# The output scatter of an expert layer adds in memory, and POOL makes its own row numbers

## Chip, core and metric

The kernel runs on one core of a Trainium2 chip. The metric is the device time of one execution in microseconds, as the median of several runs; a profiled execution gives the trace that is read here.

## What is computed

`x` is (1250, 768) float32. It goes through a graph part (layer norm, an encoder, three attention convolutions over 40000 edges, an output product), and then through this part, which the change touches:

```python
Bb, s, d = x.shape                       # x: layer norm of the result so far
xf = x.reshape(-1, d)                    # 1250 rows of 768
k = S * CAPACITY                         # 1250 * 2
scores = softmax(xf @ gate_weight.T).T   # 8 experts x 1250 rows
vals, idx = top_k(scores.reshape(-1), k) # 2500 (expert, row) pairs over all experts
gate = zeros((E * S,)).at[idx].add(vals).reshape(E, S)
h = gelu(einsum('sd,edh->esh', xf, w1) + b1)     # 768 -> 384
out = einsum('esh,ehd->esd', h, w2) + b2         # 384 -> 768
y = einsum('es,esd->sd', gate, out)
```

The result is `x + y`. Only the 2500 chosen pairs have a gate that is not zero, so an expert's products are needed for its chosen rows alone.

## The kernel before, in words

The program runs stages one after the other: counting the edges, the encoder, the projections, attention, `mix` (up to 1220 us of the span), and last `experts` (L1342), which is all that the change touches.

`experts` first normalises the rows, stores them to `xn_dram`, turns them, and makes the gate scores. VectorE then finds the 2500th largest score in rounds with TensorE (L1735 to L1765) and has `taken`, 1.0 where row and expert are chosen. From it VectorE works out a place for each chosen pair (L1778 to L1796): `cum` counts the chosen of an expert over the row groups, `grans` is the number of 128-row tiles of an expert (`each_tile` loads it into a register of each engine as its trip count), `base` the first tile of each expert, and `slot` the place of each pair; a pair that is not chosen gets slot 0 and, after the subtraction of 1, no place. Ten rounds (L1807 to L1824) spread row numbers and gates to their places by one-hot products. At the end `idx` (128 x 36, a column for each tile) has the row numbers and `gates` the gates. A place that no pair fills keeps the number 4096, which is beyond the 1250 rows, so that an indirect DMA leaves that row out. In the same rounds `x + gate * b2` is made, and SP stores it to `out_dram` (L1519 to L1522); the expert tiles add to it there.

The loop goes over the tiles of expert 0, then of expert 1 and so on, each tile with 128 places. In this run there are 24 tiles: 3, 3, 3, 4, 3, 2, 3 and 3 for the eight experts. The tile body differs for the first tile of an expert (`first`). Each engine runs its own program in order:

- **TensorE** (L2005): `first_product(n)` (L1977, 18 products of 384 columns), `turn(n + 1)` (L1968, six transposes of the gathered rows `xg`), `second_product(n - 1)` (L1993, 18 products into `f2`, two buffers), `turn_pre(n)` (L1986).
- **ScalarE** (L1656): copies the first product to `pre`, makes the high part of the turned rows (`high`, L1648), gelu, and in the first tile of experts 1 to 6 the high parts of the next expert's two weights (`split_w1`, `split_w2`).
- **VectorE** (L1870): `low(n + 1)` (L1840, low part of the turned rows), `aim_x(n + 2)` (L1832, copies a column of `idx` into `ix`), the hidden parts `hid_hi` and `hid_lo`, `add(n - 1)` (L1848: `yo = f2 * gate + yg`), `aim_y(n)` (L1836, copies a column into `iy`), and in such first tiles the low parts of the next weights (L1859, L1867).
- **POOL** (GpSimd, L1614) issues the indirect DMAs: `gather_x` (L1567) brings 128 rows of `xn_dram` into `xg`, `gather_y` (L1574) brings the same tile's rows of `out_dram` into `yg`, `scatter_y` (L1590) writes `yo` back to them, and `aim` (L1583) copies a column into `iz` for the scatter. `xg`, `yg`, `yo`, `ix`, `iy` and `iz` have one buffer each.
- **SP** loads the next weights once the ones before have been split (L1507).

What orders the work around the change are POOL's program and its semaphores. In an ordinary tile POOL issues `gather_y(n)`, `scatter_y(n - 1)`, `gather_x(n + 3)` and then does `aim(n)`; a tile is given to one expert and has no row twice, so the gather of tile n may go ahead of the scatter of tile n - 1. In an expert's first tile the rows can be those of the last tile, so the order is `scatter_y(n - 1)`, `gather_x(n + 3)`, `gather_y(n)` after a wait for all scatters (`put`), `aim(n)`. `aim(n)` waits for the scatters before it (`put`, n * 16), because it overwrites `iz`; `add(n)` waits for `iz_made`, n + 1, and so for that scatter too, which has read `yo` by then. `gather_x` waits for `ix_made`, which VectorE raises behind `low` of the tile before. Before each indirect DMA stands `hold` (L1559), a tiny POOL product with a semaphore of its own.

Of the kernel before, what the change touches and what calls it, by code (L numbers as in the profile page):

```python
# [4 lines left out]
ALU = mybir.AluOpType  # L5
# [9 lines left out]
N = 1250  # L15
# [1326 lines left out]
def experts(nc, sem, ident, y, stats, gw_dram, w1_dram, b1_dram, w2_dram, b2_dram, out_dram, xn_dram):  # L1342

    with ExitStack() as ctx:
        sb = lambda name, shape, dt: ctx.enter_context(nc.sbuf_tensor(name, shape, dt))
        with ExitStack() as late:
# [9 lines left out]
            with ExitStack() as lists:  # L1356

                sb3 = lambda name, shape, dt: lists.enter_context(nc.sbuf_tensor(name, shape, dt))
                slot = sb3("ex_slot", [P, NT, EX], F32)
                slot_i = sb3("ex_slot_i", [P, NT, EX], I32)  # L1360
                part_i = sb3("ex_part_i", [P, 2, NT, EX], I32)
                part = sb3("ex_part", [P, 2, NT, EX], F32)
                gate_b = sb3("ex_gate_b", [P, 3, NT, EX], BF16)
                left = sb3("ex_left", [P, NT, EX], F32)
                listed = sb3("ex_listed", [TT, 5, SL], F32)
                sum_i = sb3("ex_sum_i", [TT, SL], F32)
                sum_g = sb3("ex_sum_g", [TT, SL], F32)
                lo1h = sb3("ex_lo1h", [P, 2, EX, TT], BF16)
                hi1h = sb3("ex_hi1h", [P, EX, SL], BF16)
                rows = sb3("ex_rows", [P, 2, EX, 5, SL], BF16)  # L1370
# [4 lines left out]
            yg = sb2("ex_yg", [TT, D], F32)  # L1375
# [36 lines left out]
        iy = sb("ex_iy", [TT, 1], I32)  # L1412
# [91 lines left out]
        with nc.Block() as block:  # L1504
# [23 lines left out]
            def _(pool):  # L1528
# [38 lines left out]
                def gather_x(n, h):  # L1567

                    pool.wait_ge(ix_made, n + 1)
# [3 lines left out]

                def gather_y(n, h, first):  # L1574

                    if first:
                        pool.wait_ge(put, n * 16)
                    pool.wait_ge(iy_made, n + 1)
                    hold(h)
                    pool.indirect_dma_start(yg[:, :], None, out_dram[:, :], rows_at(iy), bounds_check=N - 1,  # L1580
                                            oob_is_err=False).then_inc(yg_in, 16)
# [8 lines left out]
                def scatter_y(n, h):  # L1590

                    pool.wait_ge(iz_made, n + 1)
                    pool.wait_ge(y_added, n + 3)
                    hold(h)
                    pool.indirect_dma_start(out_dram[:, :], rows_at(iz), yo[:, :], None, bounds_check=N - 1,
                                            oob_is_err=False).then_inc(put, 16)
# [6 lines left out]
                pool.memset(yg[:, :], 0.0).then_inc(numbered, 1)  # L1603
                pool.wait_ge(numbered, 15)
                gather_x(0, 0)
                pool.wait_ge(stored, PARTED * NT)
                gather_y(0, 1, False)
                aim(0, 0)
                gather_x(1, 2)
                gather_x(2, 3)  # L1610
# [3 lines left out]
                def tile(n, first):  # L1614
                    if first:
                        scatter_y(n - 1, n * 4 + 1)
                        gather_x(n + AHEAD, n * 4 + 2)
                        gather_y(n, n * 4 + 3, True)
                    else:
                        gather_y(n, n * 4 + 1, False)  # L1620
                        scatter_y(n - 1, n * 4 + 2)
                        gather_x(n + AHEAD, n * 4 + 3)
                    aim(n, n * 4 + 4)

                for e in range(EX):
                    each_tile(pool, e, done, lambda n, first: gather_x(AHEAD, 4) if first and e == 0 else tile(n, first))
                n = pool.snap(done, min_val=EX * LEAST_TILES, max_val=MOST_TILES)
                scatter_y(n - 1, n * 4 + 1)
                pool.wait_ge(put, n * 16)
                pool.wait_ge(yg_in, n * 16)  # L1630
                pool.wait_ge(xg_in, n * 16 + 16 * AHEAD)
                hold(n * 4 + 2)
# [64 lines left out]
            def _(dve):  # L1697
# [88 lines left out]
                for e in range(EX):  # L1786
# [3 lines left out]
                                       cum[:, 0:NT, :], ALU.add))  # L1790
                step(dve.tensor_tensor(slot[:, :, :], slot[:, :, :], base_n[:, :].unsqueeze(1).broadcast_to([P, NT, EX]), ALU.add))
                step(dve.tensor_tensor(slot[:, :, :], slot[:, :, :], taken[:, :, :], ALU.mult))
# [34 lines left out]
                dve.tensor_tensor(sum_i[:, :], listed[:, 0, :], listed[:, 1, :], ALU.add)  # L1827
# [3 lines left out]

                def aim_x(n):  # L1832

                    dve.tensor_copy(ix[:, :], idx[:, bass.ds(n, 1)]).then_inc(ix_made, 1)

                def aim_y(n):  # L1836

                    dve.tensor_copy(iy[:, :], idx[:, bass.ds(n, 1)]).then_inc(iy_made, 1)
# [9 lines left out]
                def add(n):  # L1848
                    dve.wait_ge(f2_full, n + 1)
                    dve.wait_ge(yg_in, n * 16 + 16)  # L1850
                    dve.wait_ge(iz_made, n + 1)
                    dve.scalar_tensor_tensor(out=yo.rearrange("p (a c) -> p a c", a=2), in0=f2[:, bass.ds(n % 2, 1), :, 0:384].rearrange("p o a n -> p (o a) n"),  # L1852
                                             scalar=gates[:, bass.ds(n, 1)], in1=yg.rearrange("p (a c) -> p a c", a=2),
                                             op0=ALU.mult, op1=ALU.add).then_inc(y_added, 1)
# [15 lines left out]
                def tile(n, e, first):  # L1870
                    low(n + 1)
                    aim_x(n + 2)
# [8 lines left out]
                    if not (first and e == 0):  # L1881
                        add(n - 1)
                        aim_y(n)
# [7 lines left out]
                aim_x(0)  # L1891
                aim_y(0)
                low(0)
                aim_x(1)
# [5 lines left out]
                dve.wait_ge(xturned, n + 2)  # L1900
                aim_x(n + 2)
# [190 lines left out]
```

## Time and profile before

| | us |
|---|---|
| median of 3 runs | 1653.04 |
| lowest and highest | 1648.76, 1653.55 |
| the profiled execution | 1653.93 |
| its span in the trace | 1652.2 |
| PE busy over the span | 1362.9 (82%) |
| VectorE (DVE) busy | 1104.1 (67%) |
| ScalarE (ACT) busy | 466.5 (28%) |
| POOL busy | 180.4 (11%) |

Times in the trace are counted from the start of the span. The span is what lies between the first and the last instruction; the profiled execution's own time is 1.7 us more. PE is TensorE's products, PEld its weight loads, DVE VectorE, ACT ScalarE; a "q" behind an engine means its sequencer. L1595 is line 1595 of the kernel. The granted clock is TensorE's, as a share of full speed. The share of the whole span says little here, for the stages have different limits; the stage of the experts lies from 1220 us to the end.

### The profile page before, as it was taken

How to read it: one execution, taken by the hardware profiler on the slowest of the kernel's cores; microseconds unless marked ns; L12 is line 12 of the kernel's file. 1: busy time of each engine (PE TensorE's matmuls, PEld its weight loads, DVE VectorE, ACT ScalarE, POOL GpSimd, SP SyncE). 2: the span in 40 equal slices, each digit the busy share in tenths (PEclk: the TensorE clock that was granted, in tenths of full speed). 3: DMA queues.
4: the chain of work that ended last, by engine and by line, in shares of the span. 5: the costliest groups of instructions: out<-in, count | busy, mean ns of one | idle time of the engine just before them, and what ended most of it. 6: DMA issues, size and time to landing. Idle time of an engine off the chain costs nothing. (4 is left out here: it accounts for less than half of the span.)

```text
span 1652.2 us, 22127 instructions
## 1 busy us (share of the span) xinstructions
PE 1362.9 (82%) x7252; PEld 1209.4 (73%) x7253; DVE 1104.1 (67%) x2084; ACT 466.5 (28%) x836; POOL 180.4 (11%) x288
## 2 busy tenths in 40 slices
PE   1878998769999799999999977999956156888875
PEld 1335565349999799999989967999953145788775
DVE  6787777559999699989989944333324785444542
ACT  2011111131121255555545524222103100333321
POOL 3000001010000000000000000000001301344443
PEclk9557999769999899999999987999976555999987
DMA  7001222655437368412232228222122312345531
GB/s 206 9 22 49 84 89 68 177 147 144 142 118 217 88 143 215 108 55 78 83 93 83 62 63 225 70 57 57 29 85 70 112 35 88 131 152 168 178 127 63
DMA packets 82491, 173.01 MB, mean 105 GB/s; under 512 B 16270, under 2 KB 45194, under 8 KB 80906
## 3 DMA queue, kind: packets, MB, share of 16 engines
q1 hardware_dynamic: 56274, 112.21, 23.6%
q10 hardware_dynamic: 20132, 36.64, 8.2%
q0 software_dynamic: 6000, 23.05, 4.3%
q8 instruction: 50, 0.82, 0.2%
q14 instruction: 35, 0.29, 0.1%
HBM read 128.32 MB, written 49.99 MB: 108 GB/s over the span
## 5 line engine op out<-in xcount | busy, mean ns | idle before, releaser
L1155 PE MATMUL at_acc<-at_h,at_q 125*125 125x193 f32 x2400 | 398.1, 330 | 14.3 <-DVE at_q L1104 10.4
L1155 PEld LDWEIGHTS at_acc<-at_h,at_q 125*125 125x125 f32 x2400 | 397.5, 190 | 14.8 <-issue 10.6
L1038 ACT ACTIVATE at_e<-at_e,src_score 125x1250 f32<-125x1250 f32 x120 | 160.5, 1339 | 155.9 <-DVE at_e L1092 155.7
L1104 DVE SCALAR_TENSOR_TENSOR at_q<-at_e,at_cntt 125x1250 f32<-125x1250 f32 x120 | 174.7, 1456 | 7.9 <-ACT at_e L1038 7.9
L409 PE MATMUL ps_c<-b1h,a1h 125*128 x476 | 148.8, 456 | 33.4 <-DVE b1h L593 29.3
L898 DVE CUSTOM_DVE_ANT_0 pj_junk<-as_bc,far 125x1250 bf16<-125x1250 f32 x120 | 166.9, 1460 | 9.2 <-PEq L698 9.2
L409 PEld LDWEIGHTS ps_c<-b1h,a1h 125*128 x476 | 53.5, 117 | 113.4 <-issue 91.2
L1092 DVE SCALAR_TENSOR_TENSOR at_e<-at_d_first,src_score 125x1250 f32<-125x1250 f32 x60 | 90.8, 1516 | 14.6 <-PEq L787 14.6
L593 DVE TENSOR_TENSOR b1h<-cols_q,col_t 125x1252 f16 x119 | 95.9, 806 | 0.0
L1531 POOL MEMSET ex_xt_hi<- 128x24 f32 x1 | 0.1, 119 | 848.6 <-POOLq L1202 848.6
L1092 DVE SCALAR_TENSOR_TENSOR at_e<-at_d_second,src_score 125x1250 f32<-125x1250 f32 x60 | 90.9, 1515 | 0.0
L1268 DVE TENSOR_TENSOR mx_y<-mx_acc,mx_bout 125x768 f32<-125x768 f32 x10 | 9.6, 958 | 119.2 <-PE mx_acc L1313 119.2
L591 DVE TENSOR_TENSOR a1h<-cells_q,near_t 125x512 f16 x119 | 54.3, 456 | 51.1 <-PE ps_c L409 46.4
L1313 PE MATMUL mx_acc<-mx_w_first,mx_emb_hi 128*125 128x384 f32 x400 | 87.3, 340 | 1.1 <-DVE mx_y L1268 1.1
L1235 ACT ACTIVATE mx_r<-mx_tp,mx_bias 128x125 f32<-128x125 f32 x180 | 47.2, 421 | 124.8 <-PE mx_tp L1299 124.8
L1313 PEld LDWEIGHTS mx_acc<-mx_w_first,mx_emb_hi 128*125 128x125 f32 x400 | 70.6, 185 | 1.4 <-issue 1.4
L1313 PE MATMUL mx_acc<-mx_w_rest,mx_emb_hi 128*125 128x384 f32 x320 | 69.6, 339 | 0.0
L1852 DVE SCALAR_TENSOR_TENSOR ex_yo<-ln_turn,ex_gates,ex_yg 128x768 f32<-128x768 f32 x24 | 24.4, 1017 | 67.3 <-DMA ex_yg<-out_dram,ex_iy 45.1
L507 ACT ACTIVATE cnt_sb<-ps_c 128x313 f32<-128x313 f32 x40 | 17.3, 433 | 183.4 <-PEq L414 183.4
L936 PE MATMUL pj_hp<-enc_w_hi,x_hi 128*125 128x384 f32 x240 | 62.6, 342 | 5.8 <-PEq L918 5.8
L135 PE MATMUL ln_turn<-ident,ln_xn 125*128 125x125 f32 x120 | 28.5, 420 | 43.3 <-DVE ln_xn L127 43.3
L1652 ACT ACTIVATE ex_xg_hi<-ex_ps 128x384 fp32r<-128x384 f32 x50 | 21.8, 489 | 146.8 <-PE ex_ps L1974 146.8
(299 smaller groups left out, 2512.6 us busy)
## 6 DMA issues: line engine op xcount, KB each, us to landing
ex_w<-in_w_dram SPq DMA_DIRECT2D x16, 1152.0 KB, 6.6
h_dram<-pj_ht ACTq DMA_DIRECT2D x30, 337.8 KB
agg_dram<-at_agg SPq DMA_DIRECT2D x12, 840.0 KB
mx_a_in<-agg_dram ACTq DMA_DIRECT2D x30, 336.0 KB
enc_w<-in_W_dram SPq DMA_DIRECT2D x24, 384.0 KB, 4.1
at_h<-h_dram ACTq DMA_DIRECT2D x2, 3377.5 KB
as_bc<-as_dram SPq DMA_DIRECT2D x12, 546.9 KB
at_d_first<-dd_dram SPq DMA_DIRECT2D x6, 1093.8 KB
```

What stands on the lines that cost most here:

```text
L135: last = pe.transpose(turn[:, k, c // 3, (c % 3) * P:(c % 3 + 1) * P], xn[:, k, c * 128:(c + 1) * 128], ident[0:P, 0:P])
L409: last = pe.matmul(ps_c[:, k, 0:SW], a1h[:, bass.ds(n % 2, 1), :, q].rearrange("p o c -> p (o c)"), b1h[:, bass.ds(n % 2, 1), :, q].rearra ...
L591: dve.tensor_tensor(a1h[:, bass.ds(m % 2, 1), :, :].rearrange("p o c q -> p (o c) q"), cells_q[:, :, :], near_t[:, k, bass.ds(g, 1), :].br ...
L593: dve.tensor_tensor(b1h[:, bass.ds(m % 2, 1), :, :].rearrange("p o c q -> p (o c) q"), cols_q[:, :, :], col_t[:, bass.ds(g, 1), :].broadca ...
L898: dve.tensor_tensor_reduce(out=junk[:, j % 2, :], in0=as_bc[:, h % 2, :], in1=far[:, j, :], scale=1.0, scalar=-3e38, op0=ALU.add, op1=ALU.max,
L936: last = pe.matmul(hp[:, t % 2, k, 0:2 * C], x_part[:, c, ts], w_part[:, c, k * 2 * C:(k + 1) * 2 * C], start=(c == 0 and x_part is x1_hi ...
L1038: act.activation(e[:, T % EB, :], e[:, T % EB, :], ACT.Exp, bias=src_score2[:, l, i, h:h + 1]).then_inc(e_made, 1)
L1092: dve.scalar_tensor_tensor(out=e[:, T % EB, :], in0=d_bc[n % 2][:, 0, :], scalar=src_score[:, l, i, h:h + 1], in1=d_bc[n % 2][:, 1, :], op ...
L1104: dve.scalar_tensor_tensor(out=q[:, T % QB, :], in0=e[:, T % EB, :], scalar=1.0, in1=cntt[:, i, :], op0=ALU.min, op1=ALU.mult).then_inc(q_ ...
L1155: last = pe.matmul(acc[:, bank(n, b), o * CH:(o + 1) * CH], q[:, T % QB, j * P:(j + 1) * P], h_sb[:, (l * NT + i) * H + h, :], start=(i == ...
L1235: last = act.activation(r[:, a + c, :], tp[:, n, c * P:(c + 1) * P], ACT.Relu, bias=bias[:, a + c:a + c + 1])
L1313: last = pe.matmul(acc[:, o, 0:384], e_part[:, k, c, 0:P], weights(part, c)[:, o * 384:(o + 1) * 384], start=(c == 0 and e_part is emb_hi ...
```

## The change

POOL copies a column of `idx` into `ix` itself, once TensorE has turned the tile before (`xturned`), and VectorE's `aim_x` and `aim_y` are gone, with `iy`, `yg` and `gather_y`. The scatter has `compute_op=ALU.add` and so adds `yo` to the rows in memory; `add(n)` only multiplies by the gate. POOL's program is the same for every tile now: `scatter_y(n - 1)`, `gather_x(n + 3)`, `aim(n)`. The wait for SP's stores of `out_dram` (`stored`) stands behind the first three `gather_x`.

Such a scatter gets a valid row in all of its 128 places. So the places that stayed empty in an expert's last tile are given to rows that this expert did not choose (with gate 0), by `spare` and `room` in the making of `slot`; and if a column is empty altogether, `empty` fills it with the row numbers of the column before.

```diff
+                empty = sb3("ex_empty", [TT, SL], F32)
+                spare = sb3("ex_spare", [P, NT, EX], F32)
+                room = sb3("ex_room", [P, EX], F32)
...
-            yg = sb2("ex_yg", [TT, D], F32)
...
                 def gather_x(n, h):
 
+                    if not (isinstance(n, int) and n == 0):
+                        pool.wait_ge(xturned, n)
+                        hold(h)
+                        h = h + 1
+                    pool.tensor_tensor(ix[:, :], idx[:, bass.ds(n, 1)], zero[:, :], ALU.add).then_inc(ix_made, 1)
                     pool.wait_ge(ix_made, n + 1)
                     hold(h)
                     pool.indirect_dma_start(xg[:, :], None, xn_dram[:, :], rows_at(ix), bounds_check=N - 1,
                                             oob_is_err=False).then_inc(xg_in, 16)
 
-                def gather_y(n, h, first):
-
-                    if first:
-                        pool.wait_ge(put, n * 16)
-                    pool.wait_ge(iy_made, n + 1)
-                    hold(h)
-                    pool.indirect_dma_start(yg[:, :], None, out_dram[:, :], rows_at(iy), bounds_check=N - 1,
-                                            oob_is_err=False).then_inc(yg_in, 16)
...
-                    pool.indirect_dma_start(out_dram[:, :], rows_at(iz), yo[:, :], None, bounds_check=N - 1,
-                                            oob_is_err=False).then_inc(put, 16)
+                    pool.indirect_dma_start(out_dram[:, :], rows_at(iz), yo[:, :], None, compute_op=ALU.add, bounds_check=N - 1,
+                                            oob_is_err=True).then_inc(put, 16)
...
                 pool.memset(xg[:, :], 0.0).then_inc(numbered, 1)
-                pool.memset(yg[:, :], 0.0).then_inc(numbered, 1)
-                pool.wait_ge(numbered, 15)
+                pool.wait_ge(numbered, 14)
                 gather_x(0, 0)
+                aim(0, 1)
+                gather_x(1, 1)
+                gather_x(2, 3)
                 pool.wait_ge(stored, PARTED * NT)
-                gather_y(0, 1, False)
-                aim(0, 0)
-                gather_x(1, 2)
-                gather_x(2, 3)
...
                 def tile(n, first):
-                    if first:
-                        scatter_y(n - 1, n * 4 + 1)
-                        gather_x(n + AHEAD, n * 4 + 2)
-                        gather_y(n, n * 4 + 3, True)
-                    else:
-                        gather_y(n, n * 4 + 1, False)
-                        scatter_y(n - 1, n * 4 + 2)
-                        gather_x(n + AHEAD, n * 4 + 3)
-                    aim(n, n * 4 + 4)
+                    scatter_y(n - 1, n * 4 + 3)
+                    gather_x(n + AHEAD, n * 4 + 4)
+                    aim(n, n * 4 + 6)
...
                 step(dve.tensor_tensor(slot[:, :, :], misc[0:P, 0:NT * EX].rearrange("p (t e) -> p t e", e=EX),
                                        cum[:, 0:NT, :], ALU.add))
+                step(dve.tensor_tensor(spare[:, :, :], node_f[:, :].unsqueeze(2).broadcast_to([P, NT, EX]), slot[:, :, :], ALU.subtract))
+                dve.tensor_scalar(room[:, :], grans_f[:, :], float(TT), None, ALU.mult)
+                step(dve.tensor_tensor(spare[:, :, :], spare[:, :, :], cum[:, NT, :].unsqueeze(1).broadcast_to([P, NT, EX]), ALU.add))
+                step(dve.tensor_tensor(slot[:, :, :], slot[:, :, :], spare[:, :, :], ALU.subtract))
+                step(dve.tensor_tensor(slot[:, :, :], slot[:, :, :], taken[:, :, :], ALU.mult))
+                step(dve.tensor_tensor(slot[:, :, :], slot[:, :, :], spare[:, :, :], ALU.add))
+                step(dve.tensor_tensor(spare[:, :, :], slot[:, :, :], room[:, :].unsqueeze(1).broadcast_to([P, NT, EX]), ALU.is_lt))
                 step(dve.tensor_tensor(slot[:, :, :], slot[:, :, :], base_n[:, :].unsqueeze(1).broadcast_to([P, NT, EX]), ALU.add))
-                step(dve.tensor_tensor(slot[:, :, :], slot[:, :, :], taken[:, :, :], ALU.mult))
+                step(dve.tensor_tensor(slot[:, :, :], slot[:, :, :], spare[:, :, :], ALU.mult))
...
-                dve.tensor_tensor(sum_i[:, :], listed[:, 0, :], listed[:, 1, :], ALU.add)
+                step(dve.tensor_tensor(sum_i[:, :], listed[:, 0, :], listed[:, 1, :], ALU.add))
+                step(dve.tensor_scalar(empty[:, :], sum_i[:, :], 0.0, None, ALU.is_equal))
+                step(dve.tensor_tensor(empty[:, 1:SL], empty[:, 1:SL], sum_i[:, 0:SL - 1], ALU.mult))
+                step(dve.tensor_tensor(sum_i[:, 1:SL], sum_i[:, 1:SL], empty[:, 1:SL], ALU.add))
...
                 def add(n):
                     dve.wait_ge(f2_full, n + 1)
-                    dve.wait_ge(yg_in, n * 16 + 16)
                     dve.wait_ge(iz_made, n + 1)
-                    dve.scalar_tensor_tensor(out=yo.rearrange("p (a c) -> p a c", a=2), in0=f2[:, bass.ds(n % 2, 1), :, 0:384].rearrange("p o a n -> p (o a) n"),
-                                             scalar=gates[:, bass.ds(n, 1)], in1=yg.rearrange("p (a c) -> p a c", a=2),
-                                             op0=ALU.mult, op1=ALU.add).then_inc(y_added, 1)
+                    dve.tensor_scalar(yo.rearrange("p (a c) -> p a c", a=2), f2[:, bass.ds(n % 2, 1), :, 0:384].rearrange("p o a n -> p (o a) n"),
+                                      gates[:, bass.ds(n, 1)], None, ALU.mult).then_inc(y_added, 1)
...
                 def tile(n, e, first):
                     low(n + 1)
-                    aim_x(n + 2)
...
                     if not (first and e == 0):
                         add(n - 1)
-                        aim_y(n)
...
-                aim_x(0)
-                aim_y(0)
                 low(0)
-                aim_x(1)
...
-                dve.wait_ge(xturned, n + 2)
-                aim_x(n + 2)
                 add(n - 1)
```

## Rows read from the trace of the kernel before

**Rows 1.** Windows by stage: each engine's busy us (instructions), granted clock, DMA share, GB/s.

```profile
1220.00:1387.00 167.00, 76.58 (x316) 56.49 (x316) 118.19 (x453) 21.22 (x31) 22.96 (x26) 0.55 0.29 87
1387.00:1652.00 265.00, 200.50 (x1092) 190.36 (x1092) 109.21 (x248) 80.35 (x159) 109.91 (x200) 0.88 0.40 133
```

**Rows 2.** Waits, 1384 to 1652: who waited for whom, total us, times, longest.

```profile
DVE ex_yo L1852 <- DMA ex_yg<-out_dram,ex_iy: 45.1, 7, 7.5
PE ex_ps L1974 <- DMA ex_xg<-xn_dram,ex_ix: 43.3, 20, 7.6
PE ex_ps L1981 <- DVE ex_xg_lo L1844: 8.5, 8, 2.1
```

**Rows 3.** Chain of waits, 1476 to 1652: start us, us, what.

```profile
1487.12 3.49 DMA out_dram<-ex_yo,ex_iz
...
1491.50 1.03 DVE ex_yo L1852
...
1493.46 7.09 DMA out_dram<-ex_yo,ex_iz
...
1501.53 4.33 DMA ex_yg<-out_dram,ex_iy
...
1508.06 0.59 POOL ex_yg L1580
...
1509.48 3.55 DMA out_dram<-ex_yo,ex_iz
...
1642.36 2.96 DMA out_dram<-ex_yo,ex_iz
```

**Rows 4.** Timeline around the first scatters: start us, us, engine, line, operation.

```profile
1415.87 1.01 DVE L1852 SCALAR_TENSOR_TENSOR ex_yo<-ln_turn,ex_gates,ex_yg 128x768 f32<-128x768 f32 x1
...
1433.66 1.41 POOL L1595 DMA_INDIRECT out_dram<-ex_yo,ex_iz  x1 [0.38 <-issue]
```

**Rows 5.** Timeline of PE: transposes of x rows, in brackets the idle time before.

```profile
1409.70 0.88 PE L1974 MATMUL ex_ps<-ident,ex_xg 128*128 128x128 f32 x6 [0.41 <-DMA ex_xg<-xn_dram,ex_ix]
...
1522.91 0.87 PE L1974 MATMUL ex_ps<-ident,ex_xg 128*128 128x128 f32 x6 [0.46 <-DMA ex_xg<-xn_dram,ex_ix]
...
1530.84 0.87 PE L1974 MATMUL ex_ps<-ident,ex_xg 128*128 128x128 f32 x6 [0.45 <-DMA ex_xg<-xn_dram,ex_ix]
```

**Rows 6.** Landings in the loop: x gathers, y gathers, scatters, the first loaded scatter.

```profile
DMA to landing us min/median/max: 2.1/4.0/6.6
...
DMA to landing us min/median/max: 3.0/3.9/4.7
...
DMA to landing us min/median/max: 2.9/3.6/7.5
...
DMA to landing us min/median/max: 6.2/6.2/6.2
```

**Rows 7.** Timeline of VectorE: the pass nearest to the new one; steps of the lists.

```profile
1236.60 0.67 DVE L127 TENSOR_SCALAR ln_xn<-x,ln_mv,ln_rs 125x768 f32<-125x768 f32 x1
...
1340.22 0.24 DVE L1791 TENSOR_TENSOR ex_slot<-ex_slot,ex_base_n 125x80 f32<-125x80 f32 x1
1340.50 0.24 DVE L1792 TENSOR_TENSOR ex_slot<-ex_slot,ex_taken 125x80 f32<-125x80 f32 x1
...
1386.78 0.20 DVE L1827 TENSOR_TENSOR ex_sum_i<-ex_listed 128x36 f32<-128x36 f32 x1
```

**Rows 8.** DMA view: GB/s in 40 slices of 1449 to 1454; issues of weights, 1384 to 1652.

```profile
GB/s 0 0 0 98 295 147 98 98 98 49 295 344 492 393 393 295 99 295 295 492 344 442 393 393 344 98 0 98 147 98 197 147 49 98 393 295 393 393 344 295
...
ex_w<-in_w_dram SPq DMA_DIRECT2D x10, 1152.0 KB, 6.9
```

**Rows 9.** Timeline of POOL, from the finished list to the first gather.

```profile
1387.46 0.74 POOL L1602 MEMSET ex_xg<- 128x768 f32 x1 [91.16 <-DVE ex_idx L1830]
1388.14 0.74 POOL L1603 MEMSET ex_yg<- 128x768 f32 x1
...
1389.80 1.21 POOL L1571 DMA_INDIRECT ex_xg<-xn_dram,ex_ix  x1 [0.66 <-POOL ex_junk L1562]
```

More of the change, by code:

```diff
@@ L1411, in experts @@
         ix = sb("ex_ix", [TT, 1], I32)
-        iy = sb("ex_iy", [TT, 1], I32)
         iz = sb("ex_iz", [TT, 1], I32)
@@ L1614, in tile @@
                 def tile(n, first):
-                    if first:
-                        scatter_y(n - 1, n * 4 + 1)
-                        gather_x(n + AHEAD, n * 4 + 2)
-                        gather_y(n, n * 4 + 3, True)
-                    else:
-                        gather_y(n, n * 4 + 1, False)
-                        scatter_y(n - 1, n * 4 + 2)
-                        gather_x(n + AHEAD, n * 4 + 3)
-                    aim(n, n * 4 + 4)
+                    scatter_y(n - 1, n * 4 + 3)
+                    gather_x(n + AHEAD, n * 4 + 4)
+                    aim(n, n * 4 + 6)
                 for e in range(EX):
-                    each_tile(pool, e, done, lambda n, first: gather_x(AHEAD, 4) if first and e == 0 else tile(n, first))
+                    each_tile(pool, e, done, lambda n, first: gather_x(AHEAD, 5) if first and e == 0 else tile(n, first))
                 n = pool.snap(done, min_val=EX * LEAST_TILES, max_val=MOST_TILES)
-                scatter_y(n - 1, n * 4 + 1)
+                scatter_y(n - 1, n * 4 + 3)
                 pool.wait_ge(put, n * 16)
-                pool.wait_ge(yg_in, n * 16)
                 pool.wait_ge(xg_in, n * 16 + 16 * AHEAD)
-                hold(n * 4 + 2)
+                hold(n * 4 + 4)
             @block.scalar
@@ L1830, in _ @@
                 dve.tensor_scalar(idx[:, :], sum_i[:, :], float(NOBODY), None, ALU.add).then_inc(seated, 1)
[L1832 to L1838, printed above, removed]
                 def low(n):
```

## The prediction, made before the changed kernel was run

> **What bounds the kernel now.** I read the windows by stage first, then the waits of the last stage, then the chain of waits through it, then the instructions around the indirect DMAs. By stage [rows 1] the change can touch only the last 432 of 1652.2 us: the ranking and list building (167 us; the edit adds to it) and the expert loop (265 us). In the loop PE is busy 200.5 of 265 us at a granted clock of 0.88, so the loop is near PE's own work but not at it. The waits [rows 2] say what stands between: PE waited 43.3 us for gathered x rows and 8.5 us for their low part; VectorE waited 45.1 us for gathered output rows. The chain [rows 3] shows the ring behind it. It goes scatter landed, the next tile's numbers copied (iz), the add into yo, the next scatter, and so on through every tile; between two scatters stands a y gather either as 1.4 us of POOL's time ahead of the scatter (1508.06 to 1509.48, ordinary tile) or with its full 4.33 us (1501.53, first tile of an expert, where it must also wait for x's row numbers, which VectorE makes only after it has split the next weights).
>
> The 24 tiles are 3, 3, 3, 4, 3, 2, 3, 3 per expert. From scatter 2 (1433.66) to the last, scatter 23 (1642.36) are 21 intervals, 208.7 us: 9.9 us each. An ordinary one has 7.9 us, the one across an expert's first tile about 16 (1493.46 to 1509.48) [rows 3, 4].
>
> **What the rings cost after the change.** PE's own ring: two transposes of x stand 7.93 us apart with 0.45 us of waiting [rows 5], so 7.5 us a tile at full clock. The x gather's ring: now POOL copies the number itself once PE has transposed the tile before. Transposes 0.9 us, then hold, copy, hold and the gap before issue, about 1.2 us by the same kinds in the trace, then 4.0 us to landing [rows 6]: 6.1 us, under 7.5. It sits behind the scatter on POOL; the scatter takes 1.03 us there and the add before it ends about 1 us before the transposes do, so I cost it at nothing, with PE's first product of 3.1 us as its cover. Its wait for the transposes also stands ahead of iz; they end some 3.2 us before the second product that the add needs, so this too is hidden. If that cover went, each us late would be a us per tile.
>
> The scatter's ring: from one landing to the next issue are 0.89 us (1490.61 to the add at 1491.50: POOL notices, holds, copies iz), the add 1.02, and 0.94 to the issue at 1493.46 [rows 3]: 2.85 us. So it is **2.85 + L**, L being the time from issue to landing. The add becomes a multiply by a scalar column, PSUM to SBUF. No such form stands in the trace at this size; the nearest are the add itself at 1.02 and a two-scalar pass SBUF to SBUF at 0.67 [rows 7]. It still reads PSUM, so I take 1.02; the other end would shorten 24 intervals by 0.35, 8 us.
>
> **L is the unknown.** A plain scatter lands after 3.5 to 3.7 us in ordinary tiles, a y gather of the same rows after a median of 3.9 [rows 3, 6]. The accumulating form must fetch the 128 output rows (393 KB) as well. Lower end: 3.5, if that costs nothing. Upper end, if the fetch runs whole before the write: a gather and a scatter in series, 3.9 + 3.6 less one issue of 1.03, so 6.5; nothing excludes still more, if rows are taken one after the other. In between: the engines' second read lasts about 1.0 us, since busy slices move 390 GB/s or so [rows 8], and reading memory adds the 0.3 us by which a gather is longer than a scatter. 3.55 + 1.0 + 0.3 gives **4.9**, and I take that as nearest, because in the trace the three indirect DMAs of a tile overlap freely rather than queue. By the Trainium skill (Collectives: The Full Stack, the bandwidth ceiling) the add in the DMA engine is itself free and costs a second source read on the same ring; the trace of before has no such DMA to agree or not, and that rule would make L about 4.6 and the time about 1620.
>
> The loads of weights make L longer. Five scatters are issued just before SP's loads of the expert after next (two of 1152 KB [rows 8]); they took 6.2 to 7.5 us, mean 6.8, 3.3 more than the others [rows 6]. That stays, with 3.3 more on top of L.
>
> **The sum.** Ahead of the loop: six more dependent steps on 125x80 tiles, 0.28 us each by their starts (1340.22 to 1340.50), and one overlapped, 1.8 us; in the list three more steps and one that is no longer overlapped, about 0.2 each, 0.8 us [rows 7]. All are on the path, since POOL waited for the list [rows 9]. POOL loses one memset of 0.7 us and gains the copy with its waits, 0.4. So the first gather is issued at 1389.80 + 2.6 - 0.7 + 0.4 = 1392.1, 2.3 later. Up to the first add all is PE's path and only the 0.41 us wait at 1409.70 [rows 5] goes, so this add moves from 1415.87 to 1417.8 [rows 4] and ends at 1418.8; the scatter follows 0.94 later, no longer behind a y gather: 1419.7. Then 23 intervals:
>
> 1419.7 + 23 x (2.85 + L) + 5 x 3.3 + L = 1501.8 + 24 L is the last landing.
>
> With L = 4.9 that is 1619.4, against 1645.3 now (1642.36 plus 2.96) [rows 3]: **25.9 us less**. Check against PE: an expert of three tiles takes 3 x 7.75 + 3.3 = 26.6 us in this ring and 22.5 + 0.9 in PE's (0.9 is PE's wait for VectorE across a first tile, 8.5 us in 8 waits [rows 2]); the two experts without loads take 7.75 a tile against 7.5. So the scatter's ring sets the end, barely. The profiled execution took 1653.93 us (span 1652.2 and 1.7 around it): 1653.9 - 25.9 = 1628.0. It lies 0.9 over the median of the runs, so I predict **1627**. The 51 small copies that leave VectorE (0.14 us each) and the y gathers' 9 MB are worth nothing by themselves: VectorE is busy 109 of 265 us [rows 1].
>
> **The rivals.** Plus or minus 0.3% is 5 us here, and 24 us of time go with each us of L; all but the last are about L and its place.
> - A, the forecast: L from 4.4 to 5.75. 1615 to 1647. 0.50, faster.
> - B, the accumulate is nearly free (L under 4.4) and PE's ring binds: 21 intervals of 7.5 plus six times 0.9, and so about 1609; with L at 4.2 about 1611. For it: the overlap of DMAs in ordinary tiles; against: a second read must take something. 0.20, faster.
> - C, slower: the scatter's landing becomes a wait that is longer than both DMAs that it replaces. Its place is the add's wait for iz, its price 24 us for each us of L, and it decides from L = 6.0, where 1501.8 + 24 L meets 1645.3; L = 6.5 gives 1666, L = 8 gives 1702. For it: the scatter already ends half of the chain of the last stage, and all of its latency lies in the open; the upper bound by rows is 6.5, and POOL may take longer to write the DMA out. Against: the overlap above. 0.18. In the Trainium skill (DMA: Bandwidth & Descriptors, two DMAs through the same engine are not ordered) read-modify-write packets of one queue were seen to read before the one ahead had written, so they overlap; no run here shows it, and it speaks against rows taken one by one.
> - D, no change: L within 5.75 to 6.15. 0.06.
> - E, the x gather takes the place of the y gather: it now fetches 128 valid rows in every tile and is issued at the scatter's heels, in the weights' loads too, where it took up to 6.6 us [rows 6]. If it lands 1 us after PE is ready in ordinary tiles and 3 in loaded ones, 16 + 15 us come onto PE's ring of B, 1640: faster still, 0.06.
>
> That gives faster 0.75, same 0.06, slower 0.19. The range reaches from B (1609) to L = 6.4 (1663) in C, which leaves out about 2 in 10: the upper part of C and a little below.
>
> **What would show it.** The landing of the scatter at its line, 4.9 us in ordinary tiles and about 8 in the five loaded ones; scatters 7.7 to 7.8 us apart, 11 across a loaded first tile; no y gather; VectorE's wait for iz the largest in the loop, PE's wait for x rows below 15 us; the first gather some 2.3 us later. L at or over 6 would break the forecast, and so would an x gather whose issue lies over 2.5 us after the transposes.

## The result, and the profile after

The changed kernel takes **1643.39 us** (median of 13 runs, 1640.33 to 1646.43), the kernel before 1654.16 in 13 runs beside them. The ratio is 0.9937 with a 95% interval of 0.9929 to 0.9945: 10.4 us faster by the ratio, where 26 had been forecast. The profiled execution took 1640.33 us, its span 1638.4; it is the fastest of the 13, 3.1 us below their median.

The windows of the changed kernel, for the two stages of [rows 1]:

```profile
1220.00:1387.00 167.00, 76.46 (x316) 56.48 (x316) 118.60 (x453) 21.21 (x31) 22.65 (x23) 0.54 0.28 87
1387.00:1638.40 251.40, 189.62 (x1092) 180.31 (x1092) 106.26 (x201) 80.37 (x159) 103.38 (x204) 0.92 0.52 126
```

The loop's window is 13.6 us shorter. PE does the same 1092 products in 189.6 us where it took 200.5, at a granted clock of 0.92 for 0.88, so it still stands idle for 62 of 251 us. The waits of that stage say for what:

```profile
POOL ex_junk L1563 <- DMA out_dram<-ex_yo,ex_iz: 56.7, 24, 4.1
...
DVE ex_yo L1841 <- POOL ex_iz L1585: 48.9, 22, 7.2
...
PE ex_ps L1955 <- DMA ex_xg<-xn_dram,ex_ix: 34.0, 18, 7.9
```

VectorE's 45.1 us of waiting for output rows [rows 2] has become 48.9 us of waiting for `iz`, which POOL can only write when the scatter has landed. PE still waits for x rows, 34.0 us for 43.3. The chain of waits shows the ring, here two scatters of ordinary tiles and one with loads of weights behind it:

```profile
1425.09 5.57 DMA out_dram<-ex_yo,ex_iz
...
1430.82 0.10 POOL ex_junk L1563
1430.99 0.16 POOL ex_iz L1585
...
1431.52 1.03 DVE ex_yo L1841
...
1432.73 0.33 POOL ex_junk L1563
...
1433.51 8.56 DMA out_dram<-ex_yo,ex_iz
...
1444.89 5.45 DMA out_dram<-ex_yo,ex_iz
```

From a landing (1425.09 + 5.57 = 1430.66) to the next issue (1433.51) are 2.85 us; the landing itself took 5.57, and 8.56 where the weights are loaded. All landings, scatters first, then x gathers; for before see [rows 6]:

```profile
DMA to landing us min/median/max: 5.3/5.7/8.7
...
DMA to landing us min/median/max: 2.7/4.3/6.7
```

The gain lies in one kind of tile alone. Between the first and the last issue of a scatter are 211.3 us, where the kernel before has 223.1. The seven intervals across an expert's first tile went from 106.1 us in sum to 74.7, 31.4 less. The sixteen others went from 7.3 us in the mean to 8.5, which gives 19.6 us back: in those tiles the y gather had been hidden, and the adding scatter is not.

The timeline of POOL shows that a scatter also occupies the engine for longer, 1.59 us for 1.03, and that the x gather is issued 2.85 us after it:

```profile
1390.43 1.23 POOL L1577 DMA_INDIRECT ex_xg<-xn_dram,ex_ix  x1 [0.67 <-POOL ex_junk L1563]
...
1425.09 1.59 POOL L1592 DMA_INDIRECT out_dram<-ex_yo,ex_iz  x1 [0.61 <-PE ex_ps L1955]
...
1427.94 1.14 POOL L1577 DMA_INDIRECT ex_xg<-xn_dram,ex_ix  x1 [0.54 <-issue]
```

The timeline of VectorE where the lists are made, for [rows 7]:

```profile
1338.45 0.24 DVE L1777 TENSOR_TENSOR ex_slot<-ex_ps,ex_cum 125x80 f32<-125x80 f32 x1
...
1341.01 0.20 DVE L1788 TENSOR_SCALAR ex_slot_i<-ex_slot 125x80 int32<-125x80 f32 x1
...
1387.00 0.20 DVE L1822 TENSOR_TENSOR ex_sum_i<-ex_listed 128x36 f32<-128x36 f32 x1
...
1388.26 0.17 DVE L1828 TENSOR_SCALAR ex_idx<-ex_sum_i 128x36 int32<-128x36 f32 x1
```

The forecast was 1501.8 + 24 L for the last landing, that is 1619.4. It came at 1633.5 (1628.15 + 5.35 in the chain). **The 14.1 us between them** are: the first scatter 2.8 us earlier (1416.9 for 1419.7), the rest of the ring as forecast (2.87 us in the mean of 23 intervals, for 2.85: +0.4), and 24 landings that sum to 150.7 us for a forecast of 24 x 4.9 + 5 x 3.3 = 134.1: +16.6. Nineteen took 5.65 us in the mean and five 8.67, for 4.9 and 8.2. (The terms are rounded. Of the 2.8 us at the start, 1.5 were there before the first changed instruction: 1338.45 for 1339.94.)

### The profile page after: what moved, and what is told of

It reads as the page before. It is cut to its first block and busy times, and to the rows that moved or that the text cites. A ratio compares the mean times of both kernels' runs of the same rounds, so it can differ in the third digit from the quotient of the medians.

```text
span 1638.4 us, 22059 instructions
## 1 busy us (share of the span) xinstructions
PE 1352.0 (83%) x7252; PEld 1198.6 (73%) x7253; DVE 1102.3 (67%) x2043; ACT 466.5 (28%) x836; POOL 173.9 (11%) x292
## 5 line engine op out<-in xcount | busy, mean ns | idle before, releaser
L1155 PE MATMUL at_acc<-at_h,at_q 125*125 125x193 f32 x2400 | 395.6, 329 | 14.3 <-DVE at_q L1104 10.4
L936 PE MATMUL pj_hp<-enc_w_lo,x_hi 128*125 128x384 f32 x240 | 62.2, 340 | 0.0
L936 PE MATMUL pj_hp<-enc_w_hi,x_lo 128*125 128x384 f32 x240 | 62.0, 340 | 0.0
```

The costliest lines, as they stand in the source:

```text
L936: last = pe.matmul(hp[:, t % 2, k, 0:2 * C], x_part[:, c, ts], w_part[:, c, k * 2 * C:(k + 1) * 2 * C], start=(c == 0 and x_part is x1_hi ...
L1155: last = pe.matmul(acc[:, bank(n, b), o * CH:(o + 1) * CH], q[:, T % QB, j * P:(j + 1) * P], h_sb[:, (l * NT + i) * H + h, :], start=(i == ...
```

## Experiments

Ratios are to the kernel before, in the same batch; the changed kernel stands at 0.9937, so 1% is 16.5 us between two of them. Each of the experiments' ratios has an interval of 0.1 to 0.3% to either side, so a difference of some 4 us between two of them is not clear of noise. "The ring" is what stands between two scatters' issues.

**x5, 1.02 us more between landing and scatter**, to see whether the ring is the path in every tile.

```diff
                 def add(n):
                     dve.wait_ge(f2_full, n + 1)
                     dve.wait_ge(iz_made, n + 1)
+                    dve.tensor_scalar(spent.rearrange("p (a c) -> p a c", a=2), f2[:, bass.ds(n % 2, 1), :, 0:384].rearrange("p o a n -> p (o a) n"),
+                                      gates[:, bass.ds(n, 1)], None, ALU.mult)
```

> The changed kernel with VectorE's product of 1.02 us before the scatter done twice (once into a tile that nobody reads). Ring theory: every us in the ring counts once a tile, so 23 to 24 times 1.0, 22 to 25 us over the changed kernel. Rival, the ring has slack against TensorE or the x gather: under 10 us more.

1668.6 us, ratio 1.0084 (1.006 to 1.0108): about 24 us above the changed kernel, 1.0 us for each of 24 tiles. Scatters lie 9.3 to 10.0 us apart in ordinary tiles (8.1 to 8.9 without the edit, 9.3 and 9.4 once each) and 12.5 to 13.0 across a loaded one (11.4 to 11.8). So time goes with the ring, one for one, as forecast.

**x4, VectorE no longer waits for the copy of `iz`** but for a signal that POOL raises as soon as the scatter has landed, ahead of `hold` and copy.

```diff
                     if not (isinstance(n, int) and n == 0):
                         pool.wait_ge(put, n * 16)
+                        pool.sem_inc(landed, 1)
                         hold(h)
...
-                    dve.wait_ge(iz_made, n + 1)
+                    dve.wait_ge(landed, n + 1)
```

> The changed kernel, but VectorE's product waits for a semaphore that POOL raises as soon as the scatter has landed, and no longer for the hold and the copy of the row numbers that POOL does next. Ring theory: 0.5 us less in each of 23 intervals, 11 to 12 us under the changed kernel, about 1632. Rival, TensorE or the x gather sets the pace: no more than 3 us less.

**1636.8 us**, ratio 0.9882 (0.9866 to 0.9899): 9 us below the changed kernel, where 11 to 12 had been expected, and the best of the kernels that compute the whole result. Its chain of waits:

```profile
1419.55 5.83 DMA out_dram<-ex_yo,ex_iz
...
1425.79 1.03 DVE ex_yo L1843
...
1427.78 0.20 POOL out_dram L1593
```

From the landing (1425.38) to the product are 0.41 us, where the changed kernel has 0.86 (1430.66 to 1431.52), and to the next issue (1427.78) 2.40 us. The interval less its landing fell from 2.87 us in the mean to 2.51, which over 23 intervals is 8.3 us, near the 9. It is 2.4 in most tiles and 3.2 to 3.4 in three of the five tiles behind a loaded one: there PE comes later than the ring.

**x1, the scatter writes and does not add**: the sum of the expert rows with what is in memory is left out.

```diff
-                    pool.indirect_dma_start(out_dram[:, :], rows_at(iz), yo[:, :], None, compute_op=ALU.add, bounds_check=N - 1,
+                    pool.indirect_dma_start(out_dram[:, :], rows_at(iz), yo[:, :], None, bounds_check=N - 1,
```

> The changed kernel with a plain scatter in place of the accumulating one (the sum with x in the output rows is left out). Ring theory (time between scatters is 2.85 us + landing, and TensorE's 7.5 us a tile is the floor): scatters land in 3.6 us as before, TensorE's ring takes over, 23 intervals of 7.5 us and six times 0.9 instead of 211 us, so 33 to 35 us under the changed kernel, about 1609. Rival, the x gather that now sits behind the scatter on POOL is what sets the pace: the scatters stay over 8 us apart and the time is within 12 us of the changed kernel's, over 1631.

1621.2 us, ratio 0.9804 (0.9781 to 0.9827): 22 us below the changed kernel, neither the 33 of my theory nor the little of the rival. What the adding costs stands in the page of both kernels. Its part on DMA queues has packets, MB, and the packets' time as a share of 16 engines' span. First the changed kernel, then x1:

```profile
q0 software_dynamic: 5616, 19.27, 5.8%
```

```profile
q0 software_dynamic: 4080, 19.27, 3.4%
```

The bytes are the same. The packets are 1536 more, 64 for each of 24 scatters, and their time is 0.058 x 16 x 1638.4 = 1520 us for 0.034 x 16 x 1616.7 = 879 us. The 641 us of difference are 1.7 us on each of 16 engines in each tile (1.6 to 1.75 with the rounding of the shares). The forecast had 1.3 for this and for memory. POOL besides issues the scatter 0.56 us more slowly. That the two lie in series is shown by the DMA view of one scatter each, 5.6 us from its issue in 40 slices (x1 from 1501.83, the changed kernel from 1510.66; the last slices of both belong to the x gather):

```profile
DMA  0000000000096939890000000000969646598843
```

```profile
DMA  0000000000000009907998596999999979905358
```

By the records of the single packets x1's scatter starts to move 1.61 us after its issue and is done at 2.75, in 64 packets of 6144 bytes that take 0.25 us each: 0.99 us on each of 16 engines. The adding one starts at 2.16 and is done at 4.93, in 128 packets of 3072 bytes that take 0.33 us each: 2.66 us on each engine. So 0.55 us are the later start and 1.67 the packets' time, 2.2 together. This scatter landed after 5.29 us; the last one of x1, in its chain of waits, after 3.08.

Why x1 stops at 22 us: the scatter's ring is no longer the path, PE is, and PE waits. Its transposes of x rows in the first loaded tile of x1:

```profile
1440.27 0.88 PE L1955 MATMUL ex_ps<-ident,ex_xg 128*128 128x128 f32 x6 [2.84 <-DMA ex_xg<-xn_dram,ex_ix]
```

In each of the five loaded tiles the x gather takes 6.7 to 7.2 us and PE waits 2.4 to 2.8; most other gathers of x1 land in 3.8 to 4.0 us (three took 4.5 to 5.7), and PE waits for hardly any of them. Only the tests with fewer loads can price this:

**x6, the changed kernel without the weight loads from expert 3 on; x10, the same with x1's plain scatter.** Experts 3 to 7 then compute with the weights of expert 2, so their own weights are left out of the result, and in x10 the sum with memory too.

```diff
-                with sp.Fori(3, EX) as e:
-                    load_weights(e)
+                for e in range(3, EX):
+                    sp.sem_inc(w1_in, 16)
+                    sp.sem_inc(w2_in, 16)
```

> The changed kernel without the weights' loads from expert 3 on (those experts work with the weights of expert 2: left out is the right weight). Ring theory: five scatters land in 5.6 instead of 8.7 us, and the five intervals of 11.5 become 8.5: 15 us under the changed kernel. Rival, the first tile of an expert is long because of VectorE's splitting of the weights: under 6 us less.

> x1's kernel (the scatter writes and does not add, so the sum of an output row with what is in memory is left out) without the weight loads from expert 3 on (their products use expert 2's weights). Theory: what kept x1 from going by TensorE's 7.2 us in every tile were the five tiles with loads (10.2 us, and about 1.5 us more in the tile behind, where TensorE waited for x rows); all tiles then take 7.2 to 7.4 us, 18 to 24 us below x1's ratio of 0.980, so 0.966 to 0.970. Rival: those tiles are long because VectorE splits the new weights in them, which it still does here: at most 10 us below x1, ratio 0.974 or more.

x6: 1632.6 us, ratio 0.9874 (0.985 to 0.9899): 10 us less, not 15. The landings of its scatters:

```profile
DMA to landing us min/median/max: 5.4/5.7/6.6
```

The long ones of 8.7 are gone. But the intervals that had 11.4 to 11.8 us still have 8.7 to 9.0, with landings of 5.9 to 6.1 instead of 5.65, and the ordinary ones are no shorter (8.3 to 8.7, and 9.6 and 9.2 after two of them). Nearly all of these 0.35 us are POOL's: in the first tiles of experts 1 to 6, in which the next weights are split, it takes 1.91 us to issue the scatter for 1.59, and x6 still has that. So the loads themselves are 2.7 us of a long landing (8.67 against 6.00), and the five landings gave back 13.4 us; the other 19 are 0.1 us longer each, for which the trace shows no reason.

x10: 1602.2 us, ratio 0.9677 (0.9657 to 0.9696), 19 us below its partner x1 and inside what was expected. From the first scatter (1418.5) to the last (1592.4) are 23 intervals of 7.56 us, and within them PE waits for x rows only three times, 0.3, 0.6 and, for the last gather, 1.1 us. In x1 they are 193.4 us (1415.3 to 1608.7). So PE's ring of 7.5 us is there when the x gather is not beside loads, and x1 loses 19.5 us to x10. Of these 13.4 stand in x1's trace as PE's wait for the x gather in the loaded tile. Another 4.7 are the clock behind that wait. In three of the five loaded tiles PE, having stood idle for 2.4 to 2.8 us, is granted half the clock for 3.4 us, and its second product takes 4.9 us for 3.4; behind the other two waits, of 2.8 us each, it stayed full, and x10 never has this in the loop. The stretch of that product in both, first x1:

```profile
1492.75:1497.53 4.78, 4.78 (x21) 4.75 (x20) 1.02 (x2) 0.88 (x2) 2.45 (x7) 0.64 0.48 157
```

```profile
1488.05:1491.28 3.23, 3.23 (x21) 3.20 (x20) 1.02 (x2) 0.99 (x3) 2.48 (x5) 1.00 0.33 121
```

So **the loads cost x1's kernel some 18 us**, 3.6 for each of five tiles. The rest is a wait of 1.4 us near the end, for an x gather beside no load (5.65 us for 4.12). The expectation had looked for a wait for x rows in the tile behind; there is none. VectorE's splitting of weights, which x10 still does, is not the cause.

**x2, the numbers for the x gather made by VectorE again** (as before the change), the rest as changed. Only what leaves POOL's program is shown; `aim_x` on VectorE is that of the kernel before.

```diff
                 def gather_x(n, h):

-                    if not (isinstance(n, int) and n == 0):
-                        pool.wait_ge(xturned, n)
-                        hold(h)
-                        h = h + 1
-                    pool.tensor_tensor(ix[:, :], idx[:, bass.ds(n, 1)], zero[:, :], ALU.add).then_inc(ix_made, 1)
                     pool.wait_ge(ix_made, n + 1)
```

> The accumulating scatter alone: VectorE makes the x gather's row numbers again, as before the change. Ring theory: nothing in the scatter's ring moves, because the x gather's wait for VectorE ends before the scatter has landed; 0 to 3 us over the changed kernel. Rival, POOL's own copy is what brought the gain: about 8 us or more over the changed kernel.

1654.95 us, ratio 0.9993 (0.9983 to 1.0002): the whole gain is gone. My theory gave it 3 us at most; the rival was right. The timeline of x2 in its first loaded tile, with POOL's two DMAs, VectorE's copy and PE's transposes:

```profile
1439.50 1.92 POOL L1587 DMA_INDIRECT out_dram<-ex_yo,ex_iz  x1 [0.45 <-issue]
...
1443.60 0.14 DVE L1827 COPY ex_ix<-ex_idx 128x1 int32 x1
...
1444.63 1.07 POOL L1572 DMA_INDIRECT ex_xg<-xn_dram,ex_ix  x1 [0.53 <-issue]
...
1451.54 0.88 PE L1959 MATMUL ex_ps<-ident,ex_xg 128*128 128x128 f32 x6 [4.41 <-DMA ex_xg<-xn_dram,ex_ix]
```

and PE's of the changed kernel in the same tile and the next:

```profile
1443.71 0.88 PE L1955 MATMUL ex_ps<-ident,ex_xg 128*128 128x128 f32 x6 [2.58 <-DMA ex_xg<-xn_dram,ex_ix]
...
1451.64 0.88 PE L1955 MATMUL ex_ps<-ident,ex_xg 128*128 128x128 f32 x6 [0.46 <-DMA ex_xg<-xn_dram,ex_ix]
```

In x2 VectorE splits the new weights first and copies the numbers at 1443.60, so the x gather leaves 5.1 us after the scatter instead of 3.7 (1433.51 to 1437.21 in the changed kernel), and PE waits 4.4 us instead of 2.6. The next interval is then PE's and has 10.1 to 10.5 us in x2, where the changed kernel has 8.3 to 9.4: 6.8 us in five tiles, of the 9.6 by which x2's loop is longer. The wait is not the whole of it. With each of the five the granted clock falls to half, and the second product takes 4.4 to 5.0 us for 3.4, 7.2 us in sum:

```profile
1452.20:1457.00 4.80, 4.80 (x21) 4.76 (x20) 1.08 (x3) 0.87 (x2) 1.73 (x4) 0.64 0.60 82
```

The changed kernel has four such products too (4.1 to 5.0 us), but there the scatter's ring is longer and all but hides them: the interval less the landing stays at 2.8 to 3.3 us.

**x9, x2 without the late loads**, to see whether the loss sits in those tiles alone. As in x6, the weights of experts 3 to 7 are left out of the result.

> x2's kernel (VectorE writes the x gather's numbers) without the weight loads from expert 3 on; experts 3 to 7 then compute with the weights of expert 2, so that is left out of the computation. Two-path theory: what x2 loses against the changed kernel (9.3 us) is lost where VectorE copies the numbers only after it has split the new weights and the gather then runs beside their loads; without the loads the late gather lands in time, and the kernel is within 4 us of x6 (ratio to before 0.987): 0.987 to 0.990. Rival: x2 loses in every tile, because the copy comes later on VectorE than on POOL whatever the loads do: 7 to 10 us above x6, ratio 0.991 to 0.994.

1635.4 us, ratio 0.9882 (0.9853 to 0.9911) against x6's 0.9874. The 9 us have shrunk to about 1, with some 6 to either side by the two intervals, and in the traces too (200.8 us from first to last scatter, 199.4 in x6). PE then waits 1.1 to 1.6 us in those tiles, and its clock stays full there. So POOL's own copy is worth something in the loaded tiles and at most little elsewhere.

**x3, the kernel before with POOL's own copy of the x numbers** (the lines that x2 takes out, put into the kernel before), and **x7, the kernel before with the filled lists** (the hunks of `spare`, `room` and `empty`).

> The kernel before with only the x row numbers copied by POOL; y gather and plain scatter stay. Ring theory: in the five loaded first tiles the y gather waits for the scatter's landing and not for the x gather, so nothing moves there; only in the first tiles of experts 6 and 7 is it issued some 2 us earlier: 3 to 5 us under the kernel before. Rival: the copy carries the change's whole gain, 9 us or more under the kernel before.

> The kernel before with only the lists filled up: the steps of slot and list that give each of the 128 places a row. Step theory: 1.7 + 0.8 us of dependent steps and 572 more rows to gather twice and write: 2.5 to 6 us over the kernel before. Rival, the fuller DMAs are themselves what cost the forecast gain: 10 us or more over it.

x3: 1657.3 us, ratio 1.0007 (0.9991 to 1.0023), nothing gained, against both theories. The intervals across a loaded first tile remain 15.7 to 16.6 us. There the full y gather still stands in the ring, as the timeline of POOL shows, with 16.2 us from scatter to scatter:

```profile
1497.01 1.42 POOL L1600 DMA_INDIRECT out_dram<-ex_yo,ex_iz  x1 [0.37 <-issue]
1500.32 1.04 POOL L1576 DMA_INDIRECT ex_xg<-xn_dram,ex_ix  x1 [0.40 <-issue]
1505.29 1.03 POOL L1585 DMA_INDIRECT ex_yg<-out_dram,ex_iy  x1 [0.54 <-issue]
...
1513.25 1.03 POOL L1600 DMA_INDIRECT out_dram<-ex_yo,ex_iz  x1 [0.16 <-issue]
```

x7: 1662.2 us, ratio 1.0038 (1.0019 to 1.0056), 6 us slower. The added passes account for 2.5; the other 4 probably go with the full rows in each gather and scatter. Its plain scatters of 128 valid rows land like those of before [rows 6], so fuller rows are not what makes the adding scatter slow:

```profile
DMA to landing us min/median/max: 3.1/3.7/7.4
```

**x8, x4 with the late loads spread over two tiles.** SyncE waits, besides, for the x rows of this tile ahead of w1 and for those of the next ahead of w2 (`n` is the number of tiles before expert e - 2).

```diff
                 def load_weights(e, n=None):
                     sp.wait_ge(w1_lo_made, e + 1)
+                    if n is not None:
+                        sp.wait_ge(xg_in, n * 16 + 16 * (AHEAD + 1))
...
                     sp.wait_ge(w2_lo_made, e + 1)
+                    if n is not None:
+                        sp.wait_ge(xg_in, n * 16 + 16 * (AHEAD + 2))
```

> x4's kernel, in which SyncE also holds back each late pair of weight loads: w1 goes out when the rows of x gathered in that tile have landed, w2 when those of the next tile have. Same bytes, spread over two tiles. Burst theory: the scatter and the x gather are long in a tile because both loads stand before them at once; then the scatter in the first tile lands after about 5.6 to 6.5 us instead of 8.8, and the x gather after 4.4 instead of 6.7; five tiles give back 1.5 to 2.2 us each: 7 to 11 us below x4's 1636.8, ratio to before 0.982 to 0.984. Rival: the bytes are paid for wherever they go, so the delay only moves into the next tile: within 3 us of x4, ratio 0.986 to 0.990.

1640.3 us, ratio 0.9903 (0.988 to 0.9925), some 3 us above x4 and within the noise of it: by the time, the rival. The scatters of x8:

```profile
DMA to landing us min/median/max: 5.5/6.1/8.2
```

The 8.8 us of x4's loaded tiles are gone, and most of the delay is spread: 6.2, 7.1 and 7.1 us in the first three tiles running, where x4 has 8.8, 5.6 and 5.9, the same sum. But the time alone misleads here. From scatter 2 to scatter 15, with four pairs of loads in between, x8 needs 115.3 us and x4 119.4: 4.0 less, of which 2.1 are in the landings and 1.9 come from PE, which is in time for the ring in every tile (its longest wait for x rows there is 2.2 us, 2.9 in x4). The next four intervals take 42.3 us in x8 and 36.8 in x4. There the held-back loads of expert 7 come too late: expert 5 has only two tiles, and ScalarE, with VectorE behind it, waits for the new weights, as the waits of x8 from 1563.5 to 1598 show:

```profile
ACT ex_w_hi L1645 <- DMA ex_w<-in_w_dram: 5.0, 1, 5.0
ACT ex_w_hi L1641 <- DMA ex_w<-in_w_dram: 4.8, 1, 4.8
```

So the run does not decide between the two. Spreading gained 1.0 us for each pair, less than the 1.5 to 2.2 of the burst theory but not nothing, and the edit lost more than that again by a stall of its own. What it is worth when no load comes late was not run.

## Why the prediction was wrong

The sign, the place and the price per microsecond were right; the size was not. Step by step:

- **Lists and start: right.** L1777 to L1788 take 2.56 us where L1789 to L1793 took 0.83 (1339.94 to 1340.77 before): 1.7 for a forecast of 1.8. From L1822 to `idx` 1.26 for 0.45: 0.8 as forecast. From the first pass (1338.45; 1339.94 before) to the first gather are 51.98 us for 49.86, 2.1 for 2.3.
- **The ring of 2.85 + L, and the product at 1.02: right.** 2.87 and 1.03. (The rows' "7.9" for an ordinary interval of before held for some only; the one just ahead of an expert's first tile mostly has 6.2 to 6.7. Nothing in the sum rests on it.) That the product could be cheaper (0.67) did not come true. x5 and x4 show that 24 us go with each us of ring.
- **The step that failed: L = 4.9**, "the engines' second read lasts about 1.0 us", and 0.3 for memory. Two things were missing: the engines spend 1.7 us more on each scatter (x1), in 64 packets more for the same bytes, and POOL writes it out in 1.59 us where a plain one takes 1.03. The latter I had only named, in C, and not put into the sum. The base of 3.55 was the smaller error and went the other way: the last scatter of x1, plain and with no y gather beside it, landed after 3.08. It cost 16.6 us, the whole of the miss in the loop. With 5.65 and 8.67 in the formula and the first scatter where it was, the last landing comes out within 0.4 us. The forecast's condition for faster, L under 5.75, held by a hair. By the Trainium skill (Collectives: The Full Stack, the bandwidth ceiling) the add is itself free and the second read is the cost, which gave about 4.6 and 1620. The runs here don't agree: the scatter took 5.65 us.
- **The x gather costed at nothing: wrong, hidden so far.** It goes out 3.3 us after the transposes in an ordinary tile (1424.63 to 1427.94) and 4.2 in a loaded one (1432.97 to 1437.21), over the 2.5 that I had named as the point where the forecast breaks. The wait for x rows is 34.0 us, not under 15. As the ring is slower still, the changed kernel loses nothing measurable by it; but x2 shows that 1.4 us more of lateness, mainly by the five loaded tiles (x9) and with PE's clock falling behind the wait, takes away the whole gain, and x1 that a faster scatter would gain 22 us and no more. Rival B's 1609 thus was no floor that this kernel could reach: with a free add it is 1621 (x1). Rival E had the mechanism and nearly the sum for the loaded tiles (15 us expected there, 18 by x1 and x10, 4.7 of them the clock, which E did not name), and was wrong on the ordinary ones (16 us expected, none found).
- **Loaded tiles, +3.3 us:** 3.0 measured, of which 2.7 go with the loads and 0.3 with POOL's slower issue in those tiles (x6). So x6 gave back 10 us, not 15.
- **The end:** from the last landing to the end of the span are 4.9 us (1633.5 to 1638.4), 6.9 before. These 2.0 us less were not forecast. They go with the y gather and not with the adding: x1, whose scatter is plain, has 4.9 from landing to end too (1611.8 to 1616.7), and x3 and x7, which keep the y gather, have 6.9. The sum of all terms, +14.1 and -2.0, is the 12 us by which the profiled execution missed 1628.0; the median missed 1627 by 16, since the profiled execution lies 3.1 us under it, where the forecast took it 0.9 over.
- **Not additive:** POOL's copy alone gains nothing (x3), the adding scatter alone nothing (x2), both together 10.4 us. There are two paths to the loaded tiles' end, the scatter ring and the x gather into PE. x2 and x9 show this for one half. For x3 the y gather in the ring is what the trace shows, but no run took it away by itself.

Left open: why the adding form moves in packets of half the size; why 19 landings of x6 are 0.1 us longer; and a second buffer for `yo`, `iz` and so two scatters in flight, which would take part of L out of the ring. That buffer was not tried.

## What to carry to other kernels

When an add in memory replaces gather, add and scatter, compare the landings that lie **in series** on the ring, not the number of DMAs: here a hidden 3.9 us gather and an open 3.6 us scatter became one open 5.7 us scatter, and the gain came only from where the gather was not hidden (31.4 us in first tiles, less 19.6 in the others). Price the time of issue on POOL and the packets together with the bytes. When the ring has one exposed latency, look at the instructions between landing and next issue first: one signal moved ahead of two small POOL instructions (x4) gave nearly as much again as the whole change.

## What the hardware showed that was not expected

- An adding scatter of 128 rows of 3072 bytes went in 128 packets of 3072 bytes where the plain one took 64 of 6144, 1.7 us more on each of 16 engines, and 5.65 us to land for 3.6 to 3.7. POOL's issue was 1.59 us for 1.03, and 1.91 in the tiles in which weights are split, with loads or without (x6).
- Two loads of 1152 KB lengthened an adding scatter by 2.7 us and the x gather behind it by 2.6 (6.57 against 4.00 in x6); spread over two tiles they lengthened two scatters by about half (x8).
- With PE's waits of 2.4 to 2.8 us in x1 (three of five) and of 4.4 us in x2 (all five) the granted clock fell to half for 3.4 us or more, which added 1.0 to 1.6 us to the product behind the wait. With the waits of 1.1 to 1.6 us in the same tiles of x9 it stayed full.
- The span ended 2.0 us sooner behind the last landing in every kernel without the y gather, whether its scatter adds (4.9 us) or not (x1, 4.9), than in those with it (6.9). Why, the traces don't show.
